# Up rows scaled and summed in fours, a third bank for row scores, and gathers of 64 partitions for half-filled tiles

## The diff under test

Three things change. ScalarE scales the gathered up halves in place instead of making a diagonal matrix, and TensorE adds four scaled rows side by side in a bank (128x512) with one product by the identity; VectorE sums the four parts when a tile is complete, and the bank is released by that sum. The first five score banks, once two for row chunks and three for score tiles, are now three and two. In the last supertile of each image, the gathers of its second tile ask for 64 partitions instead of 128. The slots of the up products move. The reduction and the sub-score functions take their bank from `row_bank` and `sub_bank` instead of the parity of the chunk.

```diff
...
 Q = 256
 SUP = NPAD // Q
 G_ALL = B * SUP
+TAIL = NTOK - (NT - 1) * P
 FH, TOPK, NE = 8, 8, 128
 EPS = 1e-5
 
...
 PAIR = 16
 NPAIR = 2 * FH * TOPK // PAIR
 PER_UP = NPAIR * PAIR
+QUAD = 4
+PER_UQ = PER_UP // QUAD
 RING = 4
 
 R_LEAD = (2, 1, 1, 2, 1, 1, 2, 1, 0, 0, 0, 0, 0)
 R_EARLY = (0, 0, 0, 0, 0, 0, 0, 0, 0, 0, 1, 1, 1)
 D_AT = (0, 0, 1, 0, 1, 2, 0, 2, 2, 2, 0, 3, 3)
-DIAG_AT = (0, 0, 0, 2, 2, 1, 2, 1, 2, 1, 2, 1, 2)
-UP_AT = (0, 0, 0, 0, 0, 2, 1, 2, 1, 2, 2, 1, 1)
-UP_LATE = (2, 2, 0, 0, 0, 0, 0, 0, 0, 0, 0, 0, 0)
+SCALE_AT = (0, 0, 0, 2, 2, 1, 2, 1, 2, 1, 2, 1, 2)
+UP_AT = (0, 0, 0, 0, 0, 0, 1, 0, 1, 0, 0, 1, 0)
+UP_LATE = (0, 1, 0, 0, 0, 0, 0, 0, 0, 0, 0, 0, 0)
 MAX_AT = 8
 SUB_HEADS = ((1, 2), (5, 6))
 SUB_AT = {(SUB_HEADS[a][c4 // 2], 8 + c4 % 2): (a, c4) for a in range(2) for c4 in range(4)}
...
     if zero(g):
         return h * 2 * NCH
     return g * PER_R - 8 + h * 2 * NCH + 2 * sum(h > at + 1 for heads in SUB_HEADS for at in heads)
+
+
+def row_bank(g, h, i):
+
+
+    return (row_base(0 if zero(g) else 1, h) + i) % 3
+
+
+def sub_bank(a, c4, att):
+
+    return sub_index(1, a, c4, att) % 3
 
 
 def sub_index(g, a, c4, att):
...
 
         bank = [ctx.enter_context(nc.psum_tensor(f"bank{i}", [P, 512], F32)) for i in range(8)]
         RB, XB, PV, UP, MISC = bank[0:2], bank[2:5], bank[5], bank[6], bank[7]
+        ROWS, SCORES = bank[0:3], bank[3:5]
 
 
         h_dram = nc.dram_tensor("h_rows", [B * NPAD, D], F32, kind="Internal").ap()
...
 
         @block.gpsimd
         def _(pool):
-            def gather(f, first_f):
+            def gather(f, first_f, last_rows):
                 for j in range(NPAIR):
                     a = j // 4
                     if j % 4 == 0:
                         pool.wait_ge(idx_ready, f * 2 + a + 1)
 
                     if not (first_f and j < RING):
-                        pool.wait_ge(up_done, f * PER_UP + (j - RING + 1) * PAIR)
+                        pool.wait_ge(up_done, f * PER_UQ + (j - RING + 1) * PAIR // QUAD)
                     settled(pool)
+                    rows = last_rows if a else P
                     for k in range(PAIR):
                         col = (j % 4) * PAIR + k
                         pool.indirect_dma_start(
-                            gat[:, (j % RING) * PAIR + k, :], None, table,
-                            bass.IndirectOffsetOnAxis(ap=idx[a][:, col:col + 1], axis=0),
+                            gat[0:rows, (j % RING) * PAIR + k, :], None, table,
+                            bass.IndirectOffsetOnAxis(ap=idx[a][0:rows, col:col + 1], axis=0),
                         ).then_inc(rows_in[2 * (j % RING) + k // 8], 16)
 
-            gather(0, True)
-            with pool.Fori(1, G_ALL) as f:
-                gather(f, False)
+            gather(0, True, P)
+            with pool.Fori(1, SUP - 1) as s:
+                gather(s, False, P)
+            gather(SUP - 1, False, TAIL)
+            with pool.Fori(1, B) as b:
+                with pool.Fori(0, SUP - 1) as s:
+                    gather(b * SUP + s, False, P)
+                gather(b * SUP + SUP - 1, False, TAIL)
 
 
         @block.scalar
...
                     act.wait_ge(z_ready, f * NPAIR + j + 1)
                     act.activation(ge[:, :], gz[:, 2, :], ACT.Exp, scale=-GELU_C).then_inc(e_ready, 1)
 
-                def diags(j, f, i0, n):
+                def scale_rows(j, f, i0, n):
 
                     for k in range(i0, i0 + n):
                         if k == 0:
                             act.wait_ge(val_ready, f * NPAIR + j + 1)
-                        u = j * PAIR + k
-
-                        if not (zero(f) and u < 8):
-                            act.wait_ge(up_done, f * PER_UP + u - 7)
-                        act.activation(diag[:, u % 8, :], idf[:, :], ACT.Copy, scale=gv[:, j % 2, k:k + 1])\
-                            .then_inc(diag_ready, 1)
+                        row = gat[:, (j % RING) * PAIR + k, D:2 * D]
+                        act.activation(row, row, ACT.Copy, scale=gv[:, j % 2, k:k + 1]).then_inc(row_scaled, 1)
 
                 def place_q(n, u):
 
...
 
                             if not (zero(g) and n < 4):
                                 act.wait_ge(pv_done, weighed(g, n - 4))
-                            act.activation(probs[:, n % 4, :], XB[n % 3][:, :], ACT.Exp, scale=E ** -0.5)\
+                            act.activation(probs[:, n % 4, :], SCORES[n % 2][:, :], ACT.Exp, scale=E ** -0.5)\
                                 .then_inc(exp_done, 1)
                             if p == 1:
                                 if h:
...
                     gelu_step(f, k + 2, dve.reciprocal(gz[:, 1, :], gz[:, 0, :]))
 
                     if j > 1 or not zero(f):
-                        dve.wait_ge(diag_ready, f * PER_UP + (j - 1) * PAIR)
+                        dve.wait_ge(row_scaled, f * PER_UP + (j - 1) * PAIR)
                     dve.tensor_tensor(gv[:, j % 2, :], gz[:, 1, :], gz[:, 3, :], ALU.mult).then_inc(val_ready, 1)
 
                 def out_add(a, f):
-                    dve.wait_ge(up_done, f * PER_UP + (a + 1) * 64)
+                    dve.wait_ge(up_done, f * PER_UQ + (a + 1) * 64 // QUAD)
 
                     if not zero(f):
                         dve.wait_ge(out_stored[a], f * 16)
                     dve.wait_ge(residual_kept, f + 1)
-                    dve.tensor_tensor(ostage[:, a, :], UP[:, 0:D], h1c[:, a, :], ALU.add).then_inc(out_ready, 1)
+                    dve.tensor_reduce(ostage[:, a, :], UP[:, :].rearrange("p (q d) -> p d q", q=QUAD), AX_X, ALU.add)\
+                        .then_inc(up_summed, 1)
+                    dve.wait_ge(up_summed, f * 2 + a + 1)
+                    dve.tensor_tensor(ostage[:, a, :], ostage[:, a, :], h1c[:, a, :], ALU.add).then_inc(out_ready, 1)
 
                 def query_parts(n):
 
...
             def supertile(g, s, att, sel, left, taken, ahead):
                 def ups(j, f, k0, n):
 
-                    for k in range(k0, k0 + n):
-                        u = j * PAIR + k
+                    for q in range(k0, k0 + n):
+                        u = j * PAIR + q * QUAD
                         if u % 64 == 0:
 
                             if u:
-                                pe.wait_ge(out_ready, f * 2 + 1)
+                                pe.wait_ge(up_summed, f * 2 + 1)
                             elif not zero(f):
-                                pe.wait_ge(out_ready, f * 2)
-                        pe.wait_ge(diag_ready, f * PER_UP + u + 1)
-                        pe.matmul(UP[:, 0:D], diag[:, u % 8, :], gat[:, (j % RING) * PAIR + k, D:2 * D],
-                                  start=(u % 64 == 0), stop=(u % 64 == 63)).then_inc(up_done, 1)
+                                pe.wait_ge(up_summed, f * 2)
+                        pe.wait_ge(row_scaled, f * PER_UP + u + QUAD)
+                        s0 = (j % RING) * PAIR + q * QUAD
+                        pe.matmul(UP[:, :].rearrange("p (q d) -> p q d", q=QUAD), idf[:, :], gat[:, s0:s0 + QUAD, D:2 * D],
+                                  start=(u % 64 == 0), stop=(u % 64 == 64 - QUAD)).then_inc(up_done, 1)
 
                 def project(n, s):
 
...
 
                     a, c = i // NCH, i % NCH
 
-                    if not (zero(n) and h == 0 and i < 2):
-                        pe.wait_ge(r_free, row_base(n, h) + i - 1)
-                    pe.matmul(RB[i % 2][:, 0:CW[c]], qst[0:SROWS, h, a * P:(a + 1) * P], kst[0:SROWS, h, c * CH:c * CH + CW[c]],
+                    if not (zero(n) and h == 0 and i < 3):
+                        pe.wait_ge(r_free, row_base(n, h) + i - 2)
+                    pe.matmul(ROWS[row_bank(n, h, i)][:, 0:CW[c]], qst[0:SROWS, h, a * P:(a + 1) * P], kst[0:SROWS, h, c * CH:c * CH + CW[c]],
                               start=True, stop=True).then_inc(r_ready, 1)
 
                 def sub_chunk(a, c4):
 
 
-                    pe.wait_ge(r_free, sub_index(g, a, c4, att) - 1)
+                    pe.wait_ge(r_free, sub_index(g, a, c4, att) - 2)
                     pe.wait_ge(x2t_ready, g)
-                    pe.matmul(RB[c4 % 2][:, :], x2t[:, a * P:(a + 1) * P], w_s[:, c4 * 512:(c4 + 1) * 512], start=True, stop=False)
-                    pe.matmul(RB[c4 % 2][:, :], ones3[:, :], brow[:, c4 * 512:(c4 + 1) * 512], start=False, stop=True)\
+                    scores = ROWS[sub_bank(a, c4, att)]
+                    pe.matmul(scores[:, :], x2t[:, a * P:(a + 1) * P], w_s[:, c4 * 512:(c4 + 1) * 512], start=True, stop=False)
+                    pe.matmul(scores[:, :], ones3[:, :], brow[:, c4 * 512:(c4 + 1) * 512], start=False, stop=True)\
                         .then_inc(r_ready, 1)
 
                 def turn_max(n, h):
...
                     jt, ft = ups_of(h - 1, g - 1) if h else ups_of(H - 1, g - 2)
                     busy = sel if h >= UPS_LAG else left
                     trail = sel if h > UPS_LAG else left and (h > 0 or taken)
```

(26 more changed lines are left out.)

## What the kernel has to compute

```python
h = tokens(x)                                  # shifts, 1x1 conv, 2x2 patches, linear: 3136 x 128 an image
h = concatenate([h, txt], axis=1)              # 3264 tokens an image: 25 tiles of 128 and one of 64
h = h + attention(layernorm(h))                # 8 heads of 16
q = layernorm(h)
# feed-forward, for each token and each of 8 heads:
s, idx = top_k(q @ Wq.T @ keys, 8)             # two halves, 128 scores each
best_s, best_pos = top_k(s0[:, None] + s1[None, :], 8)
indices = idx0 * 128 + idx1                    # 8 rows of a table of 16384
x = gelu(q . w_down[indices])
vals = x * softmax(best_s)
h = h + sum(vals * w_up[indices])              # 64 rows of 128 for each token
```

## The kernel as it stood

| | before |
|---|---|
| time, median of 3 (lowest to highest) | 9606.18 us (9601.73 to 9618.8) |
| the profiled execution: its time, its span | 9616.33 us, 9614.5 us |
| granted TensorE clock, mean of the span | 0.932 |
| TensorE busy | 8454.9 us (88%) |
| VectorE busy | 7610.0 us (79%) |
| ScalarE busy | 5698.2 us (59%) |
| GpSimd busy | 6386.8 us (66%) |
| chain that ended last, over the span | PE 59%, DVE 26%, issue 9%, POOL 4%, ACT 2% |
| the same chain in the last 314 us | gathers on POOL 64.6%, issue 21.0%, up products 3.8% |
| 2680 to 2860 us (180 us, in steady supertiles) | PE 162.31, DVE 151.13, ACT 116.27, POOL 136.07 us busy; 142 gathers |
| 9460 to 9614 us (154 us, the end) | PE 54.24, DVE 47.84, ACT 40.88, POOL 105.83 us busy; 111 gathers |

### One profiled run, no edit

How to read it: one execution, slowest core, us unless ns; L and a number is a source line. 1 busy time by engine, 2 the same in 40 slices (tenths; PEclk the granted TensorE clock), 3 DMA queues, 4 the chain that set the end, 5 groups by cost and what they waited for, 6 DMA issues and landing times.

```text
span 9614.5 us, 233473 instructions
## 1 busy us (share of the span) xinstructions
PE 8454.9 (88%) x60756; PEld 4528.6 (47%) x60756; DVE 7610.0 (79%) x35762; ACT 5698.2 (59%) x14000; POOL 6386.8 (66%) x6660
## 2 busy tenths in 40 slices
PE   7899898899898898999889888998989889888883
PEld 3344444444444444444444444444434444444443
DVE  5888888886788888888578888888858888888883
ACT  1566666665466666666456666666636666666662
POOL 0277777776377777777447777777727777777777
PEclk8999999999899999999989999999989999999996
DMA  1133333334133333333323333333323333333333
GB/s 50 33 106 107 104 100 103 100 103 121 53 107 101 105 101 103 105 103 104 103 71 105 105 103 104 105 101 105 104 76 99 104 103 103 104 101 105 101 106 100
DMA packets 373698, 941.76 MB, mean 98 GB/s; under 512 B 112025, under 2 KB 155164, under 8 KB 372252
## 3 DMA queue, kind: packets, MB, share of 16 engines
q0 software_dynamic: 319488, 872.84, 31.9%
q1 hardware_dynamic: 52764, 52.02, 1.7%
HBM read 910.78 MB, written 13.63 MB: 96 GB/s over the span
## 4 chain that ended last, share of the span: by engine, by line
PE 59%; DVE 26%; issue 9%; POOL 4%; ACT 2%; DVEq 0%; DMA 0%; ACTq 0%; POOLq 0%; SPq 0%
PE bank L1189 17%; PE bank L1257 13%; PE bank L1209 9%; DVE mxp L858 9%; PE bank L1295 8%; POOL gathered L475 4%; PE bank L1104 3%; PE bank L1217 3%; DVE gathered L791 3%; PE bank L1054 2%; DVE xd L791 2%; DVE p L941 2%; PE bank L1231 1%; DVE b L934 1%; PE bank L1218 1%
## 5 line engine op out<-in xcount | busy, mean ns | idle before, releaser
L475 POOL DMA_INDIRECT gathered<-in_table,idx x6656 | 6386.6, 960 | 3212.3 <-issue 2006.5
L620 ACT ACTIVATE probs<-bank 128x512 f32<-128x512 f32 x5408 | 3170.1, 593 | 2854.6 <-PE bank L1295 2788.8
L858 DVE TENSOR_REDUCE mxp<-bank 128x1 f32<-128x512 f32 (+1 forms) x5824 | 3539.1, 639 | 1243.5 <-PE bank L1209 1179.1
L1189 PE MATMUL bank<-gathered,diag 128*128 128x128 f32 x13312 | 2644.6, 316 | 164.1 <-ACT diag L579 164.1
L1209 PE MATMUL bank<-key_stack,query_stack 96*128 96x512 bf16 (+1 forms) x5824 | 2106.8, 375 | 731.5 <-DVE mxp L858 635.5
L1189 PEld LDWEIGHTS bank<-gathered,diag 128*128 128x128 f32 x13312 | 1985.6, 204 | 1375.9 <-issue 726.1
L579 ACT ACTIVATE diag<-idf,gv 128x128 f32<-128x128 f32 x6656 | 2355.6, 392 | 116.2 <-DVE gv L837 92.1
L1295 PE MATMUL bank<-query_stack,key_stack 128*128 128x256 bf16 x10816 | 2126.9, 282 | 101.2 <-issue 101.2
L1257 PE MATMUL bank<-probs,values 128*32 128x256 f32 x21632 | 1971.2, 412 | 0.6
L791 DVE CUSTOM_DVE_ANT_0 gathered<-x2c,gathered 128x128 f32<-128x128 f32 x6656 | 1813.1, 282 | 144.9 <-DMA gathered<-in_table,idx 144.8
L1295 PEld LDWEIGHTS bank<-query_stack,key_stack 128*128 128x128 bf16 x10816 | 1057.2, 105 | 402.2 <-ACT probs L620 169.0
(11 more groups left out here) (136 smaller groups left out, 4934.4 us busy)
## 6 DMA issues: line engine op xcount, KB each, us to landing
gathered<-in_table,idx POOLq DMA_INDIRECT x6656
probs<-in_x SPq DMA_DIRECT2D x12, 1008.0 KB, 6.2
slab<-in_x SPq DMA_DIRECT2D x8, 1008.0 KB, 5.3
slab<-in_x SPq DMA_DIRECT2D x8, 952.0 KB, 5.0
hres<-h_rows SPq DMA_DIRECT2D x52, 128.0 KB
out_rows<-ostage SPq DMA_DIRECT2D x104, 64.0 KB
h_rows<-diag SPq DMA_DIRECT2D x24, 256.0 KB, 2.4
gathered<-in_conv_w SPq DMA_DIRECT2D x1, 640.0 KB
```

The source lines that it names most:

```text
L475: pool.indirect_dma_start(gat[:, (j % RING) * PAIR + k, :], None, table, bass.IndirectOffsetOnAxis(ap=idx[a][:, col:col + 1], axis=0),).th ...
L620: act.activation(probs[:, n % 4, :], XB[n % 3][:, :], ACT.Exp, scale=E ** -0.5)\
L858: dve.tensor_reduce(mxp[:, a, c:c + 1], RB[i % 2][:, 0:CW[c]], AX_X, ALU.max).then_inc(r_free, 1)
L1189: pe.matmul(UP[:, 0:D], diag[:, u % 8, :], gat[:, (j % RING) * PAIR + k, D:2 * D], start=(u % 64 == 0), stop=(u % 64 == 63)).then_inc(up_d ...
```

## Expected

It took TensorE with VectorE, and almost equally a hidden GpSimd, to bound the steady stretch; 9606 us less 260 us (5 us, 52 times) and 26 us in the tail gave 9320 us, range 9190 to 9480.

## Timing with the edit

New time over old: 0.9688, so faster.

| | before | changed |
|---|---|---|
| median (lowest to highest) | 9603.95 us (9595.59 to 9618.8) | 9306.16 us (9298.19 to 9313.13) |
| profiled span | 9614.5 us | 9311.3 us |
| granted TensorE clock, mean | 0.932 | 0.940 |

The ratio is 0.9688, 95% interval 0.9671 to 0.9705: 3.1% faster. The forecast was 9320 us. First the page of the changed kernel: busy time of each engine, then the chain that ended last, by engine and by line.

The account below looks back on a forecast made before the run.

Parts of the forecast that it names:

- The cap: GpSimd in the steady stretch: 128 gathers need 161.5 us a supertile; gains elsewhere can take only its 7.4 us index wait.
- the stops in the builds: GpSimd's stop during a build, 155.1 us, was expected to stay.
- the quads: TensorE's four up products become one 128x512 product, 1.28 us against 0.86 us on the chain: up to 13 us a supertile.
- the forecast offer of 10 to 18 us: Per steady supertile, cheaper up products and third row bank, with VectorE's new sum costing about 1.4 us, offer this much.
- The second term: Third row bank: removes about half of TensorE's 12.3 us a supertile of waits for row-maximum reductions.
- The tail term: Last 64 gathers, asking for half the partitions: about 0.4 us off each if issue is mostly per row, 26 us.
- The rival to the other side: Two score banks and 0.86 us products make scores late, idling ScalarE then TensorE: about 9700 us; chance of slower 0.09.

## Looking back

### Why the prediction was right, and where it erred

**The main cause.** The move of one PSUM bank from the score tiles to the row chunks made the kernel faster: alone it took the time from 9610 to 9316 us, 294 us, where the whole change gave 298 us in its own comparison (9604 to 9306 us). TensorE writes a row chunk only when VectorE has reduced the one that held the bank, and each engine runs its instructions in program order. With two banks they kept stopping for one another. With three, and all else as before, VectorE's waits for row chunks fell from 1179.1 to 625.4 us. What the score tiles lost with their third bank was not measured by itself, since the two go together in every run; it is far below what the rows gained.

**The cap was right, and it set the time.** The prediction said that GpSimd needs 161.5 us for the 128 gathers of a supertile, that it waited only 7.4 us a supertile for indices, and that nothing elsewhere could give more in the steady stretch. In the changed kernel a steady supertile takes 162.0 us, GpSimd's index waits in steady supertiles went from 270.3 us to none, and gathers are 58% of the chain and the issue time of all engines 21% (4% and 9% before). That this is a limit and not only a full engine was shown by leaving one gather in eight out: the changed kernel went from 9306 to 8941 us, while the kernel before went from 9610 to 9559 us.

**The size was near in part by luck.** The prediction took 5 of the 7.4 us, 52 times, 260 us, and gave no reason for the third that it left. The change left nothing of the steady waits. But the 7.4 us held one wait behind a build, which stays, and over the whole span the steady waits were 270.3/52 = 5.2 us a supertile. The two errors cancel. The 26 us taken for the tail did not come (below); the prediction counted nothing for the first gather, whose wait is 15.8 us shorter, nor for the stops in the builds, which fell from 465.6 to 452.3 us.

**What feeds the cap was mis-sized, both ways.** The prediction gave the four-in-one up products up to 13 us a supertile and the third row bank about 6 us. With one gather in eight left out on both sides, so that GpSimd is not the limit, the bank is worth 9559 - 8862 = 697 us, 13.4 us a supertile, and the quads 9559 - 9472 = 87 us, 1.7 us a supertile with two row banks. Both together are worth 9559 - 8941 = 618 us, 11.9 us a supertile: the forecast offer of 10 to 18 us holds only by luck of opposite errors, and the cap hid both.

**The first term that failed: the quads.** They were priced as four products of 0.32 us against one of 0.86 us, durations taken from the chain. Those pieces are not the time that TensorE gives to a product. From start to the start of the next product, at the full clock, two old products (four records) hold TensorE 3303.28 - 3302.73 = 0.55 us, so four hold it 1.10 us, and the wide product holds it 3309.08 - 3308.12 = 0.96 us. First the kernel before, then the changed one:

```profile
3302.73 0.71 PE L1189 MATMUL bank<-gathered,diag 128*128 128x128 f32 x4
3303.28 0.38 PE L1295 MATMUL bank<-query_stack,key_stack 128*128 128x256 bf16 x2
```

```profile
3308.12 1.12 PE L1211 MATMUL bank<-gathered,idf 128*128 128x512 f32 x2
3309.08 0.38 PE L1318 MATMUL bank<-query_stack,key_stack 128*128 128x256 bf16 x2
```

That saves 0.14 us and not 0.42, 32 x 0.14 = 4.5 us a supertile by this estimate, before VectorE's new sum. With the quads alone TensorE's busy time fell by 154.5 us, 3.0 us a supertile, and the time by 83 us.

**The second term: the bank.** It was priced by half of TensorE's wait for the reductions, about 6 us a supertile. With room on GpSimd that wait fell from 631.9 to 358.9 us, 5.3 us a supertile, so this much was right. But it is 273 of the 697 us. On TensorE the rest is busy time: the same 60756 records took 464 us less (and 40 us more went to its other idle time). On the other side of the exchange, which the prediction did not read, VectorE's wait for rows fell from 1171.7 to 525.6 us; that is the same gain seen from the other engine, and does not add to it.

**The granted clock is part of it.** It rose from 0.935 to 0.968 when the third row bank came in with room on GpSimd. The share below full, times the span, is (1 - 0.935) x 9559 = 621 us against (1 - 0.968) x 8863 = 284 us, so by this estimate the clock gave directly at most 337 of the 697 us. In the change itself it rose from 0.932 to 0.940, but there GpSimd set the time. No run holds the clock fixed, so how much of the gain is fewer stops and how much the clock that came with them is open.

**The quads cost time once the bank is there.** With three row banks and room on GpSimd, the kernel with diagonals takes 8862 us and that with quads 8941 us, 79 us more. A known part is the sum of four parts on VectorE: 0.68 us, and 0.29 us for the residual where one addition took 0.28 us, so 0.69 x 104 = 72 us on the engine, the prediction's 1.4 us a supertile. But the granted clock differs too, 0.959 with the quads and 0.968 without: by the same estimate (1 - 0.959) x 8940 = 367 us against 284 us, 83 us. Neither was taken out by itself, so whether the sum, the longer products in TensorE's queue or the clock makes the 79 us is open. With all gathers in place nothing of it shows: 9316 us without the quads, 9306 us with them.

**The tail term was wrong.** The prediction took 0.4 us off each of the last 64 gathers, 26 us, if their cost went with the rows. A gather of 64 partitions takes 0.90 us against 0.95 us, and the 0.30 us behind it stay: 3 us. What halved is the data: while the last 64 gathers ran, the DMA engines were busy 21% of the time against 40% before. The Trainium skill ("DMA: Bandwidth & Descriptors", section "Latency and other measured facts") puts the first byte of a transfer issued by GpSimd at about 1 us and calls it an emission overhead. The instruction's 0.90 to 0.95 us are of that size, but the first byte came later here: the last gather began at 9294.23 us, and the DMA engines moved nothing from 9295.20 to 9295.80 us and 109 GB/s in the 0.6 us behind that, so it took over 1.5 us. The Trainium skill ("Perfetto Trace Analysis", section "DMA Instruction — SWDGE (GPSIMD)") says that the instruction's recorded end is the end of the making of descriptors and not of the movement of data; the trace agrees, as the chain has 2.46 us to the landing of that gather, whose instruction took 0.91 us.

**The rival to the other side did not come.** It had two score banks and long products starve ScalarE by more than the rest saved, for 9700 us. ScalarE's wait for scores fell from 2788.8 to 1899.5 us in the changed kernel, and to 1938.1 us with the bank alone.

### What to carry to other kernels

Before summing what a change saves, find the engine that is slow per item but hidden, here GpSimd at 66% busy: its time for one item with the gap behind it, times the items of a period, against the period, gives the cap. Price a product by the time from its start to the start of the next, not by its piece of the chain. When two engines hand banks to each other, read the waits of both, for one more buffer may take its time from the side that doesn't look bound. And measure the parts of a bundle with the cap lifted as well, with the granted clock beside each time: here one part gave nearly all, and the other, once the first was in, cost time that only the cap hid.

### What the runs showed of the hardware

TensorE's busy time alone does not tell how much work was done. With the same 60756 records it was 8454.9 us in the kernel before, 8199.2 us with the third row bank, and 7979.6 us with that bank and one gather in eight left out, at mean granted clocks of 0.932, 0.940 and 0.968. Its busy share stayed at 88 to 90% throughout, whether it led the chain (59%) or GpSimd did (TensorE 32%), so the share did not tell what held the kernel.

An indirect gather costs GpSimd nearly the same for half the partitions, 0.90 against 0.95 us, with 0.30 us before the next in both. A float32 product of 128x512 by the identity held TensorE 0.96 us at the full clock, and four of 128x128 held it 1.10 us.
